# Decoder on one core: a whole-number threshold search in twelve steps of six candidates, and zeros stored after the attention slots

## What was changed

The threshold search is done on whole numbers: the score's bits, made monotonic by an xor, are split into an upper and a lower 16 bits, each held exactly in f32. Each half takes six steps with strides 7^5 to 1 and six candidates. VectorE counts four of them by comparison, ScalarE two by a sum of signs (each in its own column of `cntb`), one matmul adds both. The step's formulas are four or five small instructions on VectorE. The constants of these formulas (`signed`, `room`, `offset`, `stride`, `first`) are written by GpSimd, column by column. The turning of the experts' weights begins three groups before the search; in the search its copy by ScalarE follows the two sign sums of each step. The zeros of the second output sum are stored from a wider zero tile (1 KB pieces instead of 256 B) after the slots' loop of SyncE instead of within it.

```diff
@@ -117,12 +117,14 @@
         iota16 = sb("iota16", [P, 16])
         tokp = sb("tokp", [P, 2])
         tilec = sb("tilec", [P, NT])
-        digits = sb("digits", [P, 3], I32)
+        signed, room, first = sb("signed", [P, 6]), sb("room", [P, 6]), sb("first", [P, 6])
+        stride, offset = sb("stride", [P, 6, 6]), sb("offset", [P, 6, 6])
         halfmask = sb("halfmask", [P, 384])
         blockb = sb("blockb", [P, P], BF16)
         below = sb("below", [P, P])
         blockf = sb("blockf", [P, P])
         emask = sb("emask", [P, E])
+        zero = sb("zero", [P, S])
         half = sb("half", [P, 2])
         wT = sb("wT", [P, 10, P])
         WQ, WK, WV, WO, SB, SC = 0, 2, 4, 6, 8, 9
@@ -231,11 +233,12 @@
         sc, ex, eq, cum = er[:, 0:P], er[:, P:S], ei[:, 0:P], ei[:, P:S]
         sel, pos = t1[:, 0:P], t1[:, P:S]
         g = sb("g", [P, 64])
-        uthr = sb("uthr", [P, 12], I32)
-        V, DB, F, NF = uthr[:, 0:1], uthr[:, 1:2], uthr[:, 2:5], uthr[:, 5:8]
-        shifted = sb("shifted", [P, 16, 3], I32)
-        cntb = sb("cntb", [P, 4], BF16)
-        cand = [eq, cum, sel]
+        found, tried, base = sb("found", [P, 1]), sb("tried", [P, 6]), sb("base", [P, 6])
+        cntb = sb("cntb", [P, 6], BF16)
+        cand = [eq, cum, sel, pos]
+        upper, lower = kraw[0][:, 0:P], kraw[0][:, P:S]
+        whole, parts_i = kraw[1][:, 0:P], kraw[1][:, P:S].bitcast(I32)
+        key_i, scandj = qraw[0][:, 0:P].bitcast(I32), [qraw[1][:, 0:P], qraw[1][:, P:S]]
         m8 = zT_all[0:1, 7, :]
         probs_b = probs_all[:, :, :].rearrange("p a n -> p (a n)").bitcast(BF16)
         hot_high = probs_b[:, 0:P * 16].rearrange("p (n k) -> p n k", k=16)
@@ -380,7 +383,15 @@
 
         TP = 9
 
-        DIGITS = [(b, 2) for b in range(29, 0, -2)] + [(0, 1)]
+
+
+
+        STRIDES = [7 ** i for i in range(5, -1, -1)]
+        SIGNS = (1.0, 1.0, 1.0, 1.0, -1.0, -1.0)
+        NTRY, NVEC = len(SIGNS), 4
+        NSTEP = 2 * len(STRIDES)
+
+        TURNS_FIRST = 3
 
         def row_of(n):
             return a[n].rearrange("(o n) -> o n", o=1)
@@ -498,10 +509,12 @@
                     sp.wait_ge(kv_psum, SLOTS)
                     sp.dma_start(w1n[:, :, :], a["L1_ffn_W1"].rearrange("e (t p) c -> p (e t) c", p=P)).then_inc(ld_moe, 16)
                     sp.dma_start(w3n[:, :, :], a["L1_ffn_W3"].rearrange("e (t p) c -> p (e t) c", p=P)).then_inc(ld_moe, 16)
-                    sp.dma_start(odd_sum.rearrange("(p r) (h d) -> p (r h) d", p=P, h=2),
-                                 wg_pad[:, 0:64].unsqueeze(1).to_broadcast([P, 32, 64])).then_inc(rows_out, 16)
                     sp.dma_start(w2n[:, :, :], a["L1_ffn_W2"].rearrange("e c h -> c e h")).then_inc(ld_moe, 16)
 
+
+            sp.wait_ge(pool_late, 1)
+            sp.dma_start(odd_sum.rearrange("(p r two) d -> p r (two d)", p=P, two=2),
+                         zero[:, :].unsqueeze(1).to_broadcast([P, 8, S])).then_inc(rows_out, 16)
             sp.wait_ge(z_ready[NMOE], B)
             sp.dma_start(zrows.rearrange("(t p) d -> p t d", p=P), z6[:, :, :]).then_inc(rows_out, 16)
             sp.dma_start(out.rearrange("b (t p) d -> p (b t) d", p=P), x_all[:, :, :]).then_inc(rows_out, 16)
@@ -561,6 +574,7 @@
 
                 pool.iota(iota_rev[:, :], pattern=[[-1, P]], base=P, channel_multiplier=0,
                           allow_small_or_imprecise_dtypes=True)
+                pool.memset(zero[:, :], 0.0)
                 step_(pool.memset(halfmask[:, :], 0.5))
                 for c in (0, 256):
                     ins = pool.affine_select(out=halfmask[:, c:c + P], in_=halfmask[:, c:c + P], compare_op=ALU.is_ge,
@@ -575,7 +589,16 @@
                           allow_small_or_imprecise_dtypes=True)
                 pool.iota(tilec[:, :], pattern=[[1, NT]], base=0, channel_multiplier=0,
                           allow_small_or_imprecise_dtypes=True)
-                pool.iota(digits[:, :], pattern=[[1, 3]], base=1, channel_multiplier=0)
+                for j, sign_ in enumerate(SIGNS):
+
+                    pool.memset(room[:, j:j + 1], CAP - 0.5 if sign_ > 0 else 2 * CAP - B * S - 1.0)
+                    pool.memset(signed[:, j:j + 1], sign_)
+                    for i, d in enumerate(STRIDES):
+                        off = (j + 1) * d if sign_ > 0 else 0.5 - (j + 1) * d
+                        pool.memset(offset[:, i, j:j + 1], off)
+                        pool.memset(stride[:, i, j:j + 1], sign_ * d)
+                        if i == 0:
+                            pool.memset(first[:, j:j + 1], off - sign_ * 2.0 ** 15)
                 step_(pool.memset(emask[:, :], 0.0))
                 for i in range(NT):
                     step_(pool.affine_select(out=emask[:, :], in_=emask[:, :], compare_op=ALU.not_equal, fill=1.0,
@@ -923,11 +946,27 @@
             for j in range(4):
                 act.wait_ge(zT6_psum, j + 1)
                 copy(zT6[:, 4 * j:4 * j + 4, :], banks[j][:, :]).then_inc(zT6_ready, 1)
+
+            def weights_turned(i):
+                act.wait_ge(moe_turned, i + 1)
+                copy(turn_moe[i][1], turn_bank(i)[:, :].rearrange("p (k n) -> p k n", n=P)).then_inc(moe_wT, 1)
+
+            weights_turned(0)
+            weights_turned(1)
             act.wait_ge(nm_ready, 1)
             act.activation(ex[:, :], sc[:, :], ACT.Exp, bias=g[:, 2:3]).then_inc(gate_exp, 1)
-            for i in range(len(turn_moe)):
-                act.wait_ge(moe_turned, i + 1)
-                copy(turn_moe[i][1], turn_bank(i)[:, :].rearrange("p (k n) -> p k n", n=P)).then_inc(moe_wT, 1)
+            weights_turned(2)
+            for n in range(NSTEP):
+                key, k = (upper, whole)[n // len(STRIDES)], n % len(STRIDES)
+                f = tried if k > 0 else (first, offset[:, 0, :])[n // len(STRIDES)]
+                act.wait_ge(try_ready, n + 1)
+                with nc.allow_low_precision(reason="a sum of 128 signs is a whole number of at most 8 bits"):
+                    for j in range(NVEC, NTRY):
+                        ins = act.activation(scandj[j - NVEC], key, ACT.Sign, bias=f[:, j:j + 1],
+                                             accum_out=cntb[:, j:j + 1])
+                ins.then_inc(sign_ready, 1)
+                if TURNS_FIRST + n < len(turn_moe):
+                    weights_turned(TURNS_FIRST + n)
             act.wait_ge(hot_low_ready, 1)
             act.activation(place[:, 0, :, :], hot_low, ACT.Copy, scale=tokp[:, 0:1]).then_inc(hot_tiles, 1)
 
@@ -1246,24 +1285,29 @@
                 ins = mm(o_ps[:, 0:P], wg_pad[:, 120 - E * c:248 - E * c], zT6[:, c, :], start=(c == 0), stop=(c == NT - 1))
             ins.then_inc(pick_psum, 1)
 
+            def turn_weights(i):
+                if i >= 4:
+                    pe.wait_ge(moe_wT, i - 3)
+                for k, src in enumerate(turn_moe[i][0]):
+                    ins = tr(turn_bank(i)[:, P * k:P * k + P], src, ident[:, :])
+                ins.then_inc(moe_turned, 1)
+
+            pe.wait_ge(ld_moe, 48)
+            turn_weights(0)
             pe.wait_ge(pick_ready, 1)
             tr(t_ps[0:1, 0:P], g[:, 0:1], ident[:, :]).then_inc(pick_psum, 1)
+            turn_weights(1)
             pe.wait_ge(pick_ready, 2)
             mm(t_ps[:, 128:129], m8[0:1, P:2 * P], ones[0:1, 0:1], start=True, stop=True)
             mm(t_ps[:, 136:136 + E], ones[0:1, :], m8[0:1, P:P + E], start=True, stop=True).then_inc(pick_psum, 1)
 
-
-            pe.wait_ge(ld_moe, 48)
-            for step_ in range(1 + len(DIGITS)):
-                n = 1 if step_ == 0 else 2 ** DIGITS[step_ - 1][1] - 1
-                pe.wait_ge(cnt_ready, step_ + 1)
-                mm(o_ps[:, 256:256 + n], blockb[:, :], cntb[:, 0:n], start=True, stop=True).then_inc(tot_psum, 1)
-                if step_ < len(turn_moe):
-                    if step_ >= 4:
-                        pe.wait_ge(moe_wT, step_ - 3)
-                    for k, src in enumerate(turn_moe[step_][0]):
-                        ins = tr(turn_bank(step_)[:, P * k:P * k + P], src, ident[:, :])
-                    ins.then_inc(moe_turned, 1)
+            turn_weights(2)
+            for n in range(NSTEP):
+                pe.wait_ge(cnt_ready, n + 1)
+                pe.wait_ge(sign_ready, n + 1)
+                mm(o_ps[:, 256:256 + NTRY], blockb[:, :], cntb[:, :], start=True, stop=True).then_inc(tot_psum, 1)
+                if TURNS_FIRST + n < len(turn_moe):
+                    turn_weights(TURNS_FIRST + n)
 
             pe.wait_ge(pick_ready, 3)
             mm(t_ps[:, 144:145], blockf[:, :], g[:, 20:21], start=True, stop=True)
@@ -1579,10 +1623,10 @@
                     stats_after(NSG, b)
 
             dve.wait_ge(pool_late, 2)
-            for k, (b, _) in enumerate(DIGITS):
-                ts(shifted[:, k, :], digits[:, :], b, None, ALU.logical_shift_left)
             dve.wait_ge(pick_psum, 1)
             link(dve.tensor_copy(sc[:, :], o_ps[:, 0:P]))
+
```

(59 more changed lines are left out.)

## What the kernel has to compute

```python
def _L1_ffn_ref(x, Wg, W1, W2, W3):
    b, t, c = x.shape
    e = Wg.shape[0]
    n = b * t
    capacity = max(1, int(CAPACITY_FACTOR * n / e))
    x_flat = x.reshape(n, c)
    scores = (x_flat @ Wg.T).T
    top_vals, token_idx = jax.lax.top_k(scores, capacity)
    token_w = jax.nn.softmax(top_vals, axis=-1)
    xg = x_flat[token_idx]
    h = jax.nn.silu(jnp.einsum('eic,ehc->eih', xg, W1)) * jnp.einsum('eic,ehc->eih', xg, W3)
    y = jnp.einsum('eih,ech->eic', h, W2) * token_w[..., None]
    out = jnp.zeros_like(x_flat).at[token_idx.reshape(-1)].add(y.reshape(-1, c))
    return out.reshape(b, t, c)
```

## The kernel as it stood

| | before |
|---|---|
| median of 3 runs | 580.88 us (579.14 to 582.08) |
| profiled execution, its own time | 581.34 us |
| its span | 579.6 us |
| busy: PE, DVE, ACT, POOL | 431.4, 369.5, 274.7, 280.3 us |
| GpSimd's constants of the last block | 388.94 to 396.30 us, idle 0.58 us, then `split_max` from 396.89 us |
| granted TensorE clock, 400-404, 404-408, 408-416, 416-420 us | 1.00, 0.88, 0.50, 0.84 |
| last matmul of the scores ends, VectorE goes on | 461.56 us |
| search, first count to the first use of the threshold | 463.99 to 493.64 us |
| one full step of it, matmul to matmul | 1.83 us |
| granted TensorE clock, 464-494 us | 0.52 |

### Its profile

How to read it: one execution, slowest core, us unless ns; L and a number is a source line. 1 busy time by engine, 2 the same in 40 slices (tenths; PEclk the granted TensorE clock), 3 DMA queues, 4 the chain that set the end, 5 groups by cost and what they waited for, 6 DMA issues and landing times.

```text
span 579.6 us, 10887 instructions
## 1 busy us (share of the span) xinstructions
PE 431.4 (74%) x3622; PEld 260.1 (45%) x3622; DVE 369.5 (64%) x1424; ACT 274.7 (47%) x649; POOL 280.3 (48%) x547
## 2 busy tenths in 40 slices
PE   2465988887888988989898999989797663128840
PEld 1242434544464664646465564443243532127730
DVE  6932766789969678797878757768411288712540
ACT  2212136768738568585757556666365231102210
POOL 8155634565456757557555656464020000227882
PEclk9999999999989999999999999999699655567985
DMA  7003441343341323414232331339200400001344
GB/s 186 10 28 92 125 113 31 93 120 105 83 119 40 109 68 87 141 34 119 58 92 59 92 85 41 99 85 255 66 3 2 145 1 1 0 11 51 42 34 83
DMA packets 55048, 43.57 MB, mean 75 GB/s; under 512 B 10105, under 2 KB 49489, under 8 KB 54865
## 3 DMA queue, kind: packets, MB, share of 16 engines
q1 hardware_dynamic: 50854, 39.46, 25.1%
q0 software_dynamic: 2960, 3.15, 3.7%
q10 hardware_dynamic: 1178, 0.27, 0.2%
HBM read 25.65 MB, written 17.87 MB: 75 GB/s over the span
## 4 chain that ended last, share of the span: by engine, by line
PE 42%; DVE 27%; POOL 10%; ACT 8%; issue 6%; DMA 3%; SPq 3%; POOLq 0%; ACTq 0%; DVEq 0%
PE pv_ps L1097 7%; DVE mx L1471 5%; PE work_ps L1162 5%; PE st_ps L1082 5%; ACT probs_all L808 4%; PE st_ps L1069 4%; DVE junk L1475 3%; PE score_ps L1056 3%; POOL out L705 2%; POOL odd_sum L705 2%; PE work_ps L1009 2%; DVE ei L1606 2%; PE work_ps L1024 1%; PE work_ps L994 1%; DVE zm L1529 1%
## 5 line engine op out<-in xcount | busy, mean ns | idle before, releaser
L808 ACT ACTIVATE probs_all<-st_ps 128x512 f32<-128x512 f32 x256 | 143.2, 594 | 52.8 <-PE st_ps L1082 51.9
L1475 DVE CUSTOM_DVE_ANT_0 junk<-score_ps,mask 128x256 bf16<-128x256 f32 x256 | 94.4, 418 | 48.6 <-PE score_ps L1056 48.2
L1056 PE MATMUL score_ps<-stk_all 48*128 48x256 bf16 x512 | 94.4, 293 | 12.3 <-DVE mx L1471 10.1
L1471 DVE TENSOR_REDUCE mx<-score_ps 128x2 f32<-128x512 f32 x128 | 83.7, 680 | 27.3 <-PE score_ps L1056 26.2
L1082 PE MATMUL st_ps<-stk_all 51*128 51x256 bf16 x512 | 84.2, 280 | 12.6 <-ACT probs_all L808 7.2
L1097 PE MATMUL pv_ps<-probs_all,vx 128*18 128x256 f32 x1024 | 69.4, 390 | 0.0
L1082 PEld LDWEIGHTS st_ps<-stk_all 51*128 51x128 bf16 x512 | 37.5, 96 | 55.7 <-issue 27.5
L1056 PEld LDWEIGHTS score_ps<-stk_all 48*128 48x128 bf16 x512 | 35.6, 98 | 31.3 <-DVE mx L1471 23.0
L1069 PE MATMUL st_ps<-mbias,identb 128*128 128x512 bf16 x128 | 43.5, 391 | 8.0 <-ACT probs_all L808 6.0
L594 POOL TENSOR_SCALAR shift<-mv_all 128x2 f32<-128x2 f32 x40 | 9.6, 240 | 67.6 <-DVE mv_all L1350 67.0
L762 ACT ACTIVATE z_all<-x_all,shift,inv_root 128x128 f32<-128x128 f32 x64 | 27.8, 489 | 17.0 <-POOL shift L597 16.9
(11 more groups left out here) (329 smaller groups left out, 950.8 us busy)
## 6 DMA issues: line engine op xcount, KB each, us to landing
stk_all<-kscr SPq DMA_DIRECT2D x32, 192.0 KB
stk_all<-qscr SPq DMA_DIRECT2D x32, 192.0 KB
hotw<-hotscr SPq DMA_DIRECT2D x8, 512.0 KB, 4.4
kscr<-kparts SPq DMA_DIRECT2D x16, 192.0 KB, 2.1
qscr<-qparts SPq DMA_DIRECT2D x16, 192.0 KB, 2.1
kscr<-kparts SPq DMA_DIRECT2D x16, 128.0 KB, 2.1
qscr<-qparts SPq DMA_DIRECT2D x16, 128.0 KB, 2.1
ctx_in<-in_ctx SPq DMA_DIRECT2D x8, 128.0 KB, 3.3
```

Of the source, the lines that this page charges most:

```text
L808: act.activation(probs[n % 12][:, :, :], st_ps[n % 2][:, :], ACT.Exp, scale=SCALE).then_inc(exp_done, 1)
L1056: ins = mm(score_ps[n % 2][:, S * i:S * i + S], qst[k % 3][r0:r0 + MROW, t, P * qt:P * qt + P], kst[k % 3][r0:r0 + MROW, t, :], start=True ...
L1471: dve.tensor_reduce(mx[k % 2][:, qt, 2 * pair:2 * pair + 2], s2, AX.X, ALU.max).then_inc(s_maxed, 1)
L1475: ins = dve.tensor_tensor_reduce(junk[m % 2][:, i, :], s2[:, i, :], mask[:, qt, :], 1.0, -3.0e38, ALU.mult, ALU.max, mx[k % 2][:, qt, h:h ...
```

## Timing with the edit

Faster: a run takes 0.5% less time than it did.

The changed kernel took 578.08 us (median of 20 runs, 575.83 to 581.86) beside 580.93 us of the kernel before (20 runs). The ratio is 0.995, with a 95% interval of 0.9932 to 0.9969: faster by half a per cent. The profiled execution has a span of 576.1 us beside 579.6 us. The ratios leave out executions in a slower state that the chip sometimes falls into; this touches only three of the 17 executions of the kernel before that belong to run 7, which is why the ratio there is 1.0023 although the two medians are alike.

What follows compares the result with a forecast made beforehand. It took a late attention-slot stall and the serial VectorE-TensorE threshold search to set the time. 580.9 - 2.6 (stall) - 1.3 (clock) + 0.6 (search) gave about 577.6 us, range 574.5 to 582.0.

Steps and rivals of the forecast that it cites:

- The stall: Late in the attention slots: TensorE's 4.71 us wait for the load goes, a 2.1 us wait comes; 2.6 us less.
- 2.1 forecast: TensorE's wait for GpSimd's split of the maxima, held up by the 90 new memsets: 2.1 us.
- The clock: After the old stall TensorE ran at 1.2 GHz; without the stall, another 1 to 2 us less, 1.3 in the sum.
- The search: Threshold search: 29.6 to 30.7 us instead of 29.65; the shorter search brings nothing and costs about 0.6 us.
- nine steps of 2.6 us forecast: In the search: nine steps with ScalarE's copy of turned weights and two signs take about 2.6 us each.
- The other side: Memsets start every 0.1 us, split 8 us later, new stall 2.5 us longer than the old: 584 us; slower 0.17.

Runs made afterwards that it cites:

- run 7: The changed kernel with the zeros back in their old place and form and the 90 memsets after the split: 581.47 us beside 581.42 us before, ratio 1.0023.

## Afterwards

### Why the prediction was right

The forecast was 577.6 us, from 2.6 us less at a stall, 1.3 us less by TensorE's clock, and 0.6 us more in the search. The kernel took 578.08 us.

**The main cause.** Late in the attention slots SyncE's load of a slot's turned maxima stood behind a megabyte of zeros, and TensorE waited 4.71 us for it and then worked on at 1.2 GHz. Taking the zeros away from there is what makes the kernel faster: done alone in the kernel before, it gave 573.5 us instead of 580.6 us. The zeros also get a wider form on the way; in their old place the wider form alone gave 576.2 instead of 579.0 us.

In the change this gain is cut from 7.1 to 2.9 us. Most of the cut is due to 90 small memsets which GpSimd now does ahead of the split of the same maxima: with them moved behind the split, the changed kernel took 574.8 instead of 578.1 us. The rest goes with the search. All four cases, with the new search, each against the kernel before:

| | memsets ahead of the split | memsets behind it |
|---|---|---|
| zeros in the old place and form | 0.996 (0.9929 to 0.9991) | 1.0023 (0.9993 to 1.0053) |
| zeros behind the loop, wider | 0.995 (0.9932 to 0.9969): the change | 0.9889 (0.9849 to 0.993) |

Moving the zeros is worth 1.3% where the memsets are out of the way, and nothing that shows (0.1%) where they are not. In the profiled executions with the memsets ahead, TensorE waits for the split either way, and a late load is hidden behind that wait and the slow work after it: with the zeros put back, it cost TensorE 0.72 us more.

**The stall, forecast at 2.6 us less.** The steps of it were right: TensorE waited 1.84 us for the split (2.1 forecast), the memsets started 0.03 us apart, and the wait for the load was gone. But TensorE came to the exponentials behind the load only 0.56 us sooner. The step that was mis-sized is that the work between the new wait and the load would run as fast as before. It ran at 1.2 GHz: from ScalarE's copy of the maxima to those exponentials the changed kernel took 8.9 us, and 6.8 us with the memsets behind the split, where the clock stayed up.

**The clock, forecast at 1 to 2 us less.** The work behind the load took 8.89 instead of 11.12 us, 2.2 us less. So the two terms together, 3.9 us forecast, measured 2.8 us, with another split than forecast: the time at 1.2 GHz did not go away, it moved ahead of the load and shrank from 10 to 7 us. The Trainium skill (TensorE: Matmul & The Clock Gate, Part 1: The HAM clock gate) says that TensorE's clock is either full or half and follows how busy the engine has been. The traces agree: in stretches of 1 us at this place the granted clock was 1.00 or 0.50 but for those in which it changed. It fell while TensorE waited, 2 us into the wait of 4.71 us before, and 1.3 us into the wait of 1.84 us in the changed kernel.

**The search, forecast at 0.6 us more.** From the copy of the scores to the scan behind the search it took 0.58 us more, 33.25 against 32.67 us. Five steps fewer brought next to nothing: from the first count to the first use of the threshold 29.3 instead of 29.7 us, and 0.84 us for the whole-number keys came ahead of it. The reason is that eight of the steps take 2.66 us instead of 1.83. In a step ScalarE first waits for the transposes of the same step (1.09 us), copies them, and only then counts its two candidates, while VectorE has long been ready. That this order is the cause was shown by copying each group one step later: steps of 1.99 us, a search of 28.43 us, and 573.2 us in all. Details were off (nine steps of 2.6 us forecast; the first of the nine took 2.22 us).

**How much of the hit is luck.** The three terms as measured make 2.2 us less, and the medians differ by 2.9 us. The 0.6 us between are not explained; executions of the kernel before alone spread over nearly 6 us. So the near agreement with 577.6 us is in part luck: the first two terms were 1.1 us too large together, and more than half of that came back from differences that no part of the change accounts for.

**The other side, forecast at 584 us** if the memsets started 0.1 us apart, did not come: they start 0.03 us apart.

Left open: how much a short wait is worth by itself. With nothing but 90 memsets added to the kernel before, the time was 578.28 beside 578.98 us, which shows no difference. In its profiled execution the clock did not fall with the 1.84 us wait but during a second one of 3.28 us. What decides when it falls was not tried.

### What to carry to other kernels

A transfer that nobody waits for can still cost by its place in an in-order queue: look at what is issued behind it, and move it to where nothing urgent follows. Before constants or other small work are put on a lightly loaded engine, look for what stands next on that engine and who waits for it; here 2.6 us of memsets cost 3.3 us of the kernel, once the zeros were out of the way. While the zeros still held the load up, the same memsets cost nothing. And when part of a serial loop is given to a second engine to relieve the first, put the work on which nothing in the loop depends behind that part and not ahead of it, even if it comes a step later.

### What the runs showed of the hardware

The time of an issue on SyncE's queue tells more of the queue than of the transfer. The megabyte of zeros took 4.44 us to issue in 256 B pieces and 5.10 us in 1 KB pieces at the same place, with the expert weights issued just ahead of it, and 0.61 us in 1 KB pieces where nothing was in flight. What the wide pieces do give is rate. In the 6 us that begin 6 us after the start of the zeros' issue, in which the zeros and the next load are in flight, the queues moved 356 GB/s with wide pieces and 239 GB/s with 256 B pieces. The Trainium skill (DMA: Bandwidth & Descriptors, Why small descriptors are slow) says that each packet carries a fixed overhead, which weighs on pieces of 256 B; the measured rates agree in direction.

A one-column memset on GpSimd is shown as busy for 0.10 us, but 90 of them in a row start every 0.03 us.

In a wait of TensorE of 1.84 or 1.86 us the clock fell to 1.2 GHz in three profiled executions (the changed kernel, the same with the zeros put back, and the same with ScalarE's copies a step later). In that of the kernel before with nothing but the memsets added it did not. In another, with wide zeros in the old place, the clock fell only 2.6 us after a wait of 2.43 us had ended; where the wait for the load was 0.37 us or less and the split was not waited for, it stayed up. A wait of TensorE can so cost more or less than its length from one execution to the next. The kernel before alone spread from 578.87 to 584.6 us over 20 runs.
